# Attention weights kept in SBUF instead of PSUM, and four of seven pieces of a row sum moved behind the batch's last reply

### What is the reference?

```python
def _gat_layer(x, src, dst, W, a_src, a_dst, b):
    N = x.shape[0]
    H, C = a_src.shape
    h = (x @ W).reshape(N, H, C)
    alpha_s = jnp.einsum('nhc,hc->nh', h, a_src)
    alpha_d = jnp.einsum('nhc,hc->nh', h, a_dst)
    e = jax.nn.leaky_relu(alpha_s[src] + alpha_d[dst], NEG_SLOPE)
    m = jax.ops.segment_max(e, dst, num_segments=N)
    m = jnp.where(jnp.isfinite(m), m, 0.0)
    ex = jnp.exp(e - m[dst])
    den = jax.ops.segment_sum(ex, dst, num_segments=N)
    alpha = ex / (den[dst] + 1e-16)
    msg = h[src] * alpha[:, :, None]
    out = jax.ops.segment_sum(msg, dst, num_segments=N)
    return out.reshape(N, H * C) + b
...
for l in range(W.shape[0]):
    x = jax.nn.relu(_gat_layer(x, src, dst, W[l], att_src[l], att_dst[l], bias[l]))
```

### What does the change do?

The exponents of a batch go to a new SBUF tile `edge_weight` of 128 by 128, the same for both halves, and `weigh` reads them there. Of the first picked row of a batch, pieces 0 to 2 are still summed at the end of the batch before; pieces 3 to 6 follow in the batch itself, behind the last reply and ahead of the first sums of edges.

```diff
--- before.py
+++ after.py
@@ -135,6 +135,7 @@
         SB = sb("SB", [P, P])
         LW = sb("LW", [P, 4, P + HEADS])
         scales = sb("scales", [P, HEADS])
+        edge_weight = sb("edge_weight", [P, P])
         lone = sb("lone", [P, 8])
 
         iota_row = sb("iota_row", [P, P])
@@ -950,7 +951,7 @@
                 def exps(half, it):
 
                     act.wait_ge(SEM["exponent"], 4 * it + (t.base["exponent"] + 2 * half + 1))
-                    nc.scalar.activation((psA, psB)[half][:, PARTS * P:(PARTS + 1) * P], SB[:, :], ACT.Exp)
+                    nc.scalar.activation(edge_weight[:, :], SB[:, :], ACT.Exp)
                     nc.scalar.activation(G[:, BG * half:BG * (half + 1), :, D:WT].rearrange("p s k h -> p (s k) h"),
                                          SB3, ACT.Exp).then_inc(SEM["exp_made"], 1)
                     act.wait_ge(SEM["exponent"], 4 * it + (t.base["exponent"] + 2 * half + 2))
@@ -1386,7 +1387,7 @@
                     logits(0, q)
                 for n in range(HEAD_ASKS):
                     reply(0, 0, n)
-                sum_row(1, 0, range(PIECES_OF_ROW))
+                sum_row(1, 0, range(0, 3))
 
                 def batch(it, half, more=True):
 
@@ -1410,6 +1411,7 @@
 
                     pe.wait_ge(SEM["hot_built"], 8 * it + (t2.base["hot_built"] + BG * half + 1))
                     reply(it, half, HEAD_ASKS)
+                    sum_row(b + 1, 0, range(3, PIECES_OF_ROW))
                     add_edges(0)
                     add_edges(1)
                     logits_next(0)
@@ -1423,7 +1425,7 @@
                     logits_next(2)
                     reply_next(3)
                     logits_next(3)
-                    sum_row(b + 2, 0, range(PIECES_OF_ROW))
+                    sum_row(b + 2, 0, range(0, 3))
 
                 for it in range(BATCHES // 2):
                     batch(it, 0)
@@ -2274,7 +2276,7 @@
 
                 def weigh(slot):
                     rows = G[:, slot:slot + 2, :, 0:D].rearrange("p s k (h c) -> p (s k) h c", h=HEADS)
-                    w = (psA, psB)[slot // BG][:, PARTS * P:(PARTS + 1) * P].rearrange("p (t h) -> p t h", h=HEADS)[:, slot % BG * U:(slot % BG + 2) * U, :]
+                    w = edge_weight[:, :].rearrange("p (t h) -> p t h", h=HEADS)[:, slot % BG * U:(slot % BG + 2) * U, :]
                     v.tensor_tensor(rows, rows, w.unsqueeze(3).broadcast_to([P, 2 * U, HEADS, C]), ALU.mult)\
                      .then_inc(SEM["rows_ready"], 1)
```

### Where does the old version spend its time?

The page is one execution under the profiler, slowest core; times in us unless marked ns, Lnnn a source line. Parts: engine busy times, 40 slices in busy tenths (PEclk is TensorE's granted clock), DMA queues, the critical chain, the costliest instruction groups (busy, mean ns, idle before and its releaser), DMA issues.

```text
span 11855.3 us, 171732 instructions
## 1 busy us (share of the span) xinstructions
PE 7949.7 (67%) x51030; PEld 6539.1 (55%) x51030; DVE 5644.2 (48%) x18634; ACT 4128.4 (35%) x10816; POOL 7666.6 (65%) x7948
## 2 busy tenths in 40 slices
PE   0299741165555555999677777767777776777776
PEld 0188631144444444788566666656666665666665
DVE  8555500055555545223455555555555555555555
ACT  0199500044444442010233333333333333333332
POOL 2877777757777771000477777757777766777775
PEclk8555675576666665999777777777777777777777
DMA  9144441145555540888555555545555554555554
GB/s 295 43 103 103 108 123 44 44 111 148 147 148 147 148 101 14 248 250 250 146 160 160 157 159 160 156 115 155 158 159 157 160 143 128 155 158 160 156 160 131
DMA packets 1489318, 1709.03 MB, mean 144 GB/s; under 512 B 684282, under 2 KB 1199398, under 8 KB 1488288
## 3 DMA queue, kind: packets, MB, share of 16 engines
q1 hardware_dynamic: 1150800, 1294.43, 35.5%
q0 software_dynamic: 253984, 321.17, 12.9%
q10 hardware_dynamic: 83664, 82.78, 2.1%
HBM read 1433.00 MB, written 266.21 MB: 143 GB/s over the span
## 4 chain that ended last, share of the span: by engine, by line
POOL 51%; issue 20%; PE 16%; DVE 7%; DMA 3%; ACT 2%; DVEq 1%; POOLq 0%; SPq 0%; PEldq 0%; ACTq 0%
POOL sb_HG L704 38%; POOL edge_counts L758 13%; PE sums L1104 5%; PE sums L1228 4%; DVE sb_ACC L2307 2%; DMA sb_HG<-attention_table,sb_NOW 1%; ACT sb_H L830 1%; PE psA L1228 1%; PE psB L1228 1%; PE psD L1228 1%; PE psC L1228 1%; PE psC L1377 1%; DVE sb_HG L1536 1%; DVE sb_HG L1537 1%; ACT sb_HG L834 1%
## 5 line engine op out<-in xcount | busy, mean ns | idle before, releaser
L704 POOL DMA_INDIRECT sb_HG<-attention_table,sb_NOW x4674 | 4462.9, 955 | 2821.7 <-issue 1402.5
L1104 PE MATMUL sums<-sb_HG 128*128 128x100 f32 x9984 | 1921.2, 379 | 441.7 <-issue 420.4
L1377 PE MATMUL psC<-sb_BOUNDS 128*128 128x300 bf16 x14994 | 2111.7, 300 | 86.4 <-DMA sb_BOUNDS<-picks 84.8
L830 ACT ACTIVATE sb_H<-sb_iota_row,sb_H 128x128 f32<-128x128 f32 x6656 | 2029.4, 388 | 305.3 <-PE sums L1104 246.4
L1104 PEld LDWEIGHTS sums<-sb_HG 128*128 128x128 f32 x9984 | 1883.1, 292 | 451.6 <-issue 423.3
L758 POOL DMA_INDIRECT edge_counts<-sb_HG x1625 | 1634.2, 1006 | 697.4 <-issue 490.7
L704 POOL DMA_INDIRECT sb_HG<-feature_table,sb_NOW x1612 | 1541.0, 956 | 595.0 <-issue 491.0
L1377 PEld LDWEIGHTS psC<-sb_BOUNDS 128*128 128x128 bf16 x14994 | 1458.8, 100 | 650.1 <-DMA sb_BOUNDS<-picks 147.7
L2307 DVE TENSOR_TENSOR sb_ACC<-sb_ACC,sums 128x100 f32 x4992 | 1274.9, 255 | 1037.9 <-PE sums L1104 488.9
L1114 PEld LDWEIGHTS sums<-sb_HG 128*128 128x128 f32 x6656 | 1316.7, 298 | 347.3 <-issue 346.3
L1114 PE MATMUL sums<-sb_HG 128*128 x6656 | 1339.8, 384 | 167.6 <-issue 85.2
(11 more groups left out here) (539 smaller groups left out, 9833.4 us busy)
## 6 DMA issues: line engine op xcount, KB each, us to landing
sb_BOUNDS<-picks SPq DMA_DIRECT2D x2142, 224.0 KB
sb_HG<-edge_counts SPq DMA_DIRECT2D x1152, 256.0 KB, 3.4
picks<-sb_BOUNDS SPq DMA_DIRECT2D x357, 448.0 KB, 3.0
sb_H<-rel_rows SPq DMA_DIRECT2D x312, 512.0 KB
sb_HG<-in_edge_attr_dram SPq DMA_DIRECT2D x201, 384.0 KB
edge_counts<-sb_LW ACTq DMA_DIRECT2D x12, 6272.0 KB, 42.3
sb_HG<-attention_table,sb_NOW POOLq DMA_INDIRECT x4674
edge_counts<-sb_HG POOLq DMA_INDIRECT x1625
```

The costliest lines, as they stand in the source:

```text
L704: pool.indirect_dma_start(to, None, rows, bass.IndirectOffsetOnAxis(ap=index, axis=0)).then_inc(landed, 16)
L830: last = nc.scalar.activation(apart[place][:, c, :], iota_row[:, :], ACT.Abs, bias=REL_neg[place][:, ds(k + c, 1)])
L1104: last = nc.tensor.matmul(bank[:, k // 4, k % 4 * width:(k % 4 + 1) * width], HOT[:, hot, k, :], G[:, slot, k, 0:width], start=True, stop= ...
L1377: last = nc.tensor.matmul(psC[:, 0:PARTS * WT], pick_ring[:, piece % PICK_RING, k, :], table_parts[:, s, :, :].rearrange("p t d -> p (t d) ...
```

### How long did it take before?

| | |
|---|---|
| time, median of 3 runs | 11857.15 us (11848.54 to 11857.39) |
| profiled execution, time | 11857.15 us |
| profiled execution, span | 11855.3 us |
| TensorE matmul busy | 7949.7 us (67%) |
| VectorE busy | 5644.2 us (48%) |
| ScalarE busy | 4128.4 us (35%) |
| GpSimd busy | 7666.6 us (65%) |
| gathers of the attention stage (L704) | 4674, mean 955 ns, 4462.9 us busy |
| those gathers' idle time with nothing waited for | 1402.5 us |
| exponents of a batch (L953) | 78 into psA and 78 into psB, mean 281 ns |

### Did it help?

The edit cost 1.9% of the run time.

| | before | after |
|---|---|---|
| median | 11856.14 us (4 runs, 11848.54 to 11857.39) | 12070.73 us (4 runs, 12070.4 to 12087.84) |
| ratio | | 1.0186, 95% interval 1.0168 to 1.0204 |
| profiled execution | 11857.15 us | 12096.98 us |
| gathers of the attention stage, mean and busy | 955 ns, 4462.9 us | 1007 ns, 4707.2 us |

The change makes the kernel 214.6 us slower. The profiled execution after is the longest of the five on record; against the profiled one of before it is 239.8 us longer, and the gathers' busy time alone grew by 4707.2 - 4462.9 = 244.3 us.

What follows compares the result with a forecast made beforehand. GpSimd's gather issuing was taken to bound the attention stage, without slack. Weighing 3.41 - 1.25 - 0.6 = 1.5 us lost per batch, over 156 batches 240 us, gave 12095 us, range 11980 to 12240.

Steps and rivals of the forecast that it cites:

- What bounds the stage: Attention stage: GpSimd issuing row gathers is the bound, thirty asks at 1.25 us making the 37.5 us of a batch.
- The moved matmuls: Row sum on TensorE: four of seven pieces moved behind the last reply, worth nothing because GpSimd does not wait for TensorE.
- 3.7 us were to reach the reply sooner: Last reply of a batch: moving 28 matmuls, at 6.46 us for 49, brings it 3.7 us sooner.
- ScalarE's write of the exponents to SBUF: Exponents in the attention stage: ScalarE writing them to SBUF instead of PSUM costs the same.
- The new place: Weighing on VectorE: with both inputs in SBUF, each instruction stops an ask until it ends, 1.5 us lost per batch.
- The strongest case against: Weighing with its broadcast input doesn't stop the asks; time stays about 11855 us; chance 0.10 of being within 0.2%.
- Whether a gather gets in between the two instructions: Between a batch's two weighing instructions one ask gets in, so the loss is 1.5 us per batch.
- The other branch: No ask gets in between the two weighing instructions: 2.8 us lost per batch, 435 us in all.
- The size: Whole kernel: 1.5 us lost per batch over 156 batches is 240 us, 140 to 340 by phase.
- phase: First ask's place in the weighing, 0 to 1.25 us, taken as 0.6; loss 0.9 to 2.2 us per batch.

### Why was the prediction right?

**The cause.** The kernel became slower, 11856.14 to 12070.73 us (ratio 1.0186, 1.0168 to 1.0204), because the weighing (VectorE's multiplication of the gathered rows by the exponents, two instructions of 1.75 us per batch) now has both inputs in SBUF, and an indirect gather that GpSimd begins meanwhile is stopped until the instruction ends. GpSimd issues gathers without a pause in this stage, so each stop is added to the time. With only the exponents' place changed the kernel took 12053.58 us; with the exponents in SBUF as well but read from PSUM, 11840.77 us beside 11848.99 us of before on that chip.

**What bounds the stage.** The prediction took GpSimd as the bound from its timeline: gathers of 0.95 us to issue, 0.30 us apart, no wait above 0.3 us between them, 30 gathers and 37.5 us per batch, though the page gives GpSimd only 65% busy. That held. After the change the waits between gathers were the same, and the gathers' busy time rose by 244.3 us in an execution that was 239.8 us longer.

**The moved matmuls.** Moving four of seven pieces behind the last reply was put at nothing, for TensorE is not what GpSimd waits for. That held, though one figure on the way did not: 3.7 us were to reach the reply sooner, and VectorE's wait for it shrank by 1.8 us per batch (374.3 to 91.8 us in all), for it had been only 2.4 us per batch. With the move alone the kernel took 11831.95 us, ratio 0.9987 (0.9978 to 0.9997). This is within the 0.2% meant by "nothing", but a gain of some 17 us may be real; about 13 us of the 23 us between the profiled executions lay ahead of any changed instruction. ScalarE's write of the exponents to SBUF was forecast to cost the same; it took 311 ns in place of 281 ns, and GpSimd doesn't wait for it.

**The new place.** The prediction read the price from a subtraction of 5.26 us with two SBUF inputs at the start of a layer of the kernel before, during which a gather of normally 0.95 us began that took 5.17 us and ended 0.82 us after it. After the change the gathers ended 0.82 and 0.83 us behind the two weighing instructions. The strongest case against, that a weighing whose second input is read as a broadcast doesn't stop gathers, fell by this. These gathers read their index column from SBUF (sb_NOW). The Trainium skill, "SBUF — State Buffer", under "SBUF: two separate sides", says that a VectorE instruction with two SBUF inputs contends with a GpSimd instruction that reads SBUF, and that the one that comes second waits for the whole of the other. Where the gather came second, the trace agrees, with 2.09 and 1.36 us in place of 0.95 us. Where the gather came first, it does not: in 103 of 156 batches after the change a gather was running when the weighing began, and the weighing neither began later nor took longer there, 1.75 us for its first instruction as in the other 53.

**Whether a gather gets in between the two instructions.** This was the step with the largest fork, 1.5 or 2.8 us per batch, and was taken from a single row: a gather that lost 0.03 us in a run of short instructions. The other branch, 435 us, lay outside the stated range of 11980 to 12240 us, so the range leaned on that one row. It held: two gathers were stretched, 1.44 us per batch over the whole trace. With the weighing put into one instruction, the one gather that meets it lost 2.73 us per batch, and the kernel took 12255.34 us (ratio 1.0347, 1.033 to 1.0365).

**The size.** 240 us were forecast and 214.6 us measured, in medians; the profiled execution was 239.8 us longer. The term is loss per batch = length of the two weighing instructions (3.41 us) - distance of two gathers (1.25 us) - phase, which is how far into the weighing the first gather meets it; the prediction set it at 0.6 us, about the middle, which gives 1.56 us (it wrote 1.5). A stopped gather loses 0.12 us less than what is left of the instruction at its start, so the phase is the gather's start behind the weighing's plus 0.12 us: in the profiled execution after, 0.57 + 0.12 = 0.69 us, a loss of 1.44 us per batch; with only the exponents' place changed, 0.69 + 0.12 = 0.81 us and 1.33 us per batch. The last batch of each layer loses nothing, as no gather is left to stop. That the mean came near the middle is in part luck. The phases are not spread evenly: after the change, of the 153 batches with a loss, 64 had the first stopped gather begin about 0.8 us behind the weighing and 47 about 0.15 us, and the prediction had no row on that. Times of one kernel also differ between executions (12070.4 to 12096.98 us with the one of the profile); whether the phases differ between them too is not shown, for each kernel has one trace.

### What carries over to other kernels?

Look for the engine that never pauses in the stage, not for the highest share of the page, and ask of each new operand what it takes from that engine. Where GpSimd issues indirect gathers at its limit, keep one input of VectorE's long two-input instructions in PSUM; a tile moved to SBUF "for nothing" cost 1.4 us per batch here. Where it can't be, a long instruction cut in two lets a gather through: two of 1.75 us cost 214.6 us where one of 3.35 us cost 406.4 us.

### What did the runs show of the hardware?

- A gather that begins while a VectorE instruction with two SBUF inputs runs ends 0.81 to 0.83 us behind it, whether that instruction lasts 1.75, 3.35 or 5.26 us. With only the exponents' place changed, gathers that began in the last 0.2 us ahead of the weighing or up to 0.015 us behind its start took 0.94 to 0.96 us, and each that began 0.025 us behind it or later was stopped.
- A gather that is already running holds the weighing up neither at its start nor in its length (1.75 us with and without one).
- Between two such instructions that follow each other without a pause, one waiting gather gets in, at no cost to VectorE that the trace shows: the pair took 3.42 us after and 3.41 us before.
- ScalarE's exponent, 128 by 128 values, took 311 ns into SBUF and 281 ns into PSUM.
- Each weighing instruction of VectorE took the same time with its second input in SBUF (1752 ns) as in PSUM (1748 ns): seen from its own rows, the change cost nothing.
